# A graph network's message stage: one chunk's addition of two parts moves from VectorE to GpSimd

## The chip, the core and the metric

The kernel runs on one core of a Trainium2 chip. The core has five engines that run side by side and meet only at semaphores: TensorE (PE, matmuls; PEld is its loading of weights), VectorE (DVE), ScalarE (ACT), GpSimd (POOL) and SyncE (SP). The metric is the device time of the whole kernel in microseconds; lower is better.

## The reference

Two graph layers on 2,500 nodes and 82,500 edges sorted by receiver. The change lies in the first one, which sends a message along each edge and sums them by receiver:

```python
sh1 = sqrt(3) * edge_vectors / (r + 1e-09)
h = silu(edge_lengths_embedding @ fc_w1 / sqrt(NB))
w = (h @ fc_w2 / sqrt(NH)).reshape(-1, NPATH, MUL)      # 5 paths of 64
s = node_features[:, :MUL][sender]
v = node_features[:, MUL:].reshape(-1, MUL, 3)[sender]
dot = einsum('eui,ei->eu', v, sh1)
crs = cross(v, sh1[:, None, :])
m0 = (w[:, 0] * s + w[:, 3] * dot * inv_sqrt3) * inv_sqrt2
m1 = (w[:, 1, :, None] * s[:, :, None] * sh1[:, None, :] + w[:, 2, :, None] * v
      + w[:, 4, :, None] * crs * inv_sqrt2) * inv_sqrt3
agg0 = segment_sum(m0, receiver) / 16
agg1 = segment_sum(m1, receiver) / 16
```

Two linear maps, the residual and a layer norm follow, and then an edge attention layer with a feed-forward part.

## The kernel before

Stages follow one another: tables, messages, order, project, attend, output. The change is inside `stage_messages`. Edges lie in chunks of 128 (one edge per partition), and four chunks make a super-chunk. A step handles one super-chunk for one window of 128 nodes. Loops run over turns of `TURN` = 4 steps (u = 0 to 3), and the number of turns is read from a table; here 164 steps run, 41 turns. In each step i:

- GpSimd copies four columns of sender numbers into `idx` (`senders`, line 482) and issues four indirect gathers of node rows into `feat` (line 489), three steps ahead of their use. The copy for the next gather stands between the second and the third gather of a step, and waits for `m_prod`, VectorE's count of finished steps.
- ScalarE scales each chunk's rows by the three vector components into `vsh` (line 525), and applies the silu (line 511).
- TensorE, in order: `weights` of the next step (four pairs of matmuls into `ps_w`, line 555), for even u a `hidden_pair` for two later steps (line 546), and then the sum by receiver. For each chunk c the one-hot matrix `hot` is multiplied with the parts of `msg` into `ps_a` (lines 573, 575 and 578). A message row has three parts of 256 columns, and the parts are summed in PSUM by separate matmuls. For chunk 3 (`ADDED`) the first part's matmul (line 578) is left out, because its columns have been added into the second part beforehand. TensorE starts step i when VectorE has finished it (`m_prod`), and counts `m_used` at the end.
- VectorE: waits for `m_used` (TensorE's step i-2), makes `hot` by comparing two SBUF tiles (line 102), adds the last finished `ps_a` into `sums` (line 596), makes dot and cross products from `vsh` (lines 619 to 624, each with two SBUF inputs), then multiplies the parts with the weights in PSUM (lines 629, 631, 634 and 639). Between 634 and 639 stands the addition of the two parts of chunk 3 (line 637), in place in SBUF. Line 639 counts `m_prod`.

`ps_w` has one buffer; `hot`, `msg` and `ps_a` have two; `feat` and `vsh` four. Each engine does its instructions in program order.

Of the kernel before, what the change touches and what calls it, by code (L numbers as in the profile page):

```python
# [22 lines left out]
ALU = mybir.AluOpType  # L23
# [6 lines left out]
MUL = 64  # L30
D = 4 * MUL
# [24 lines left out]
TURN = 4  # L56
# [10 lines left out]
ADDED = 3  # L67
# [30 lines left out]
def one_hots(dve, g, out, sc, w):  # L98

    nodes = g.iota_node[:, bass.ds(w * (P // 2), P)].rearrange("p (a n) -> p a n", a=1).broadcast_to([P, CHUNKS, P])  # L100
    receivers = g.rec[:, bass.ds(sc * CHUNKS, CHUNKS), 0:1].broadcast_to([P, CHUNKS, P])
    return dve.tensor_tensor(out, nodes, receivers, ALU.is_equal)  # L102
# [313 lines left out]
def stage_messages(nc, g):  # L416
    with ExitStack() as ctx:
        def sb(name, shape, dt=F32):
            return ctx.enter_context(nc.sbuf_tensor(name, shape, dt))
# [8 lines left out]
        msg = sb("msg", [P, 2, CHUNKS, 3 * D + 1])  # L428
# [11 lines left out]
        m_cross = ctx.enter_context(nc.semaphore("m_cross"))  # L440
        m_dot = ctx.enter_context(nc.semaphore("m_dot"))
        m_prod = ctx.enter_context(nc.semaphore("m_prod"))
        m_plain = ctx.enter_context(nc.semaphore("m_plain"))
        m_used = ctx.enter_context(nc.semaphore("m_used"))
        m_clear = ctx.enter_context(nc.semaphore("m_clear"))
        m_acc = ctx.enter_context(nc.semaphore("m_acc"))
# [27 lines left out]
        @block.gpsimd  # L474
        def _(pool):
            turns = pool.value_load(g.turns[0:1, 0:1], min_val=0, max_val=MAX_TURNS)

            def senders(i, u):

                sc, _w = step_of(nc, pool, g.code, i)  # L480
                pool.wait_ge(m_prod, i + 1)
                pool.tensor_copy(idx[:, u, :], g.src_i[:, bass.ds(sc * CHUNKS, CHUNKS)]).then_inc(m_idx, 1)

            def gather(i, u):

                pool.wait_ge(m_idx, i + 1)
                pool.sem_inc(g.asked, 1)
                for c in range(CHUNKS):
                    pool.indirect_dma_start(  # L489
                        out=feat[:, u, c, 0, :, :].rearrange("p a b -> p (a b)"), out_offset=None, in_=g.x_rows,  # L490
                        in_offset=bass.IndirectOffsetOnAxis(ap=idx[:, u, c:c + 1], axis=0),
                    ).then_inc(m_snd[u], 16)
                    if c == 1:
                        senders(i + 1, (u + 1) % TURN)

            pool.sem_inc(m_idx, 1)
            senders(1, 1)
            for u in range(1, TURN - 1):
                gather(u, u)
            with pool.Fori(0, turns) as t:  # L500
                for u in range(TURN):
                    gather(t * TURN + u + TURN - 1, (u + TURN - 1) % TURN)

        @block.scalar
        def _(act):
# [30 lines left out]
        @block.tensor  # L536
        def _(pe):
            turns = pe.value_load(g.turns[0:1, 0:1], min_val=0, max_val=MAX_TURNS)

            def hidden_pair(u, landed):  # L540

                pe.wait_ge(m_emb[0], landed)
                pe.wait_ge(m_emb[1], landed)
                for step in range(2):
                    rows = slice(step * NH, (step + 1) * NH)
                    pe.matmul(ps_h[:, step, 0:SUPER // 2], g.w1[rows, :], emb[rows, u // 2 % 2, :], start=True, stop=True,  # L546
                              skip_group_check=True).then_inc(m_hps, 1)

            def weights(i, u):

                pe.wait_ge(m_hid, i + 1)
                for c in (0, 2, 1, 3):
                    half, at = c // 2, (c % 2) * P
                    rows = slice(half * NH, (half + 1) * NH)
                    mm = pe.matmul(ps_w[:, c, 0:NPATH * MUL], hid[rows, u % 2, at:at + P], g.w2[rows, half, :],  # L555
                                   start=True, stop=True, skip_group_check=True)
                    mm.then_inc(m_w, 1)

            hidden_pair(0, 16)
            weights(0, 0)  # L560
            pe.wait_ge(m_clear, 2)
            with pe.Fori(0, turns) as t:
                for u in range(TURN):
                    i = t * TURN + u

                    pe.wait_ge(m_prod, i + 1 + TURN)
                    weights(i + 1, u + 1)
                    if u % 2 == 0:
                        hidden_pair(u + 2, t * (16 * TURN // 2) + 16 * (u // 2 + 2))
                    out = ps_a[:, u % 2, :]  # L570
                    for c in range(CHUNKS):
                        rows = msg[:, u % 2, c]
                        pe.matmul(out[:, 0:D + 1], hot[:, u % 2, c, :], rows[:, 2 * D:3 * D + 1], start=(c == 0),  # L573
                                  stop=False, skip_group_check=True)
                        mm = pe.matmul(out[:, 0:D], hot[:, u % 2, c, :], rows[:, D:2 * D], start=False,  # L575
                                       stop=(c == ADDED), skip_group_check=True)
                        if c != ADDED:
                            pe.matmul(out[:, MUL:D], hot[:, u % 2, c, :], rows[:, MUL:D], start=False, stop=False,  # L578
                                      skip_group_check=True)
                    mm.then_inc(m_used, 1)  # L580

        @block.vector
        def _(dve):
# [15 lines left out]
            with dve.Fori(0, turns) as t:  # L599
                for u in range(TURN):  # L600
                    i = t * TURN + u
                    sc, w = step_of(nc, dve, g.code, i)
                    if u < 2:
                        _sc, w_before = step_of(nc, dve, g.code_before, i)
                    else:
                        w_before = earlier.pop(0)
                    if u == 0:
                        earlier = []
                    earlier.append(w)
                    v, f = vsh[:, u], feat[:, u]  # L610
                    at = lambda row, part: v.offset + row * D + part * MUL
                    cut = lambda offset, step: bass.AP(v.tensor, offset, [v.ap[0], [3 * D, CHUNKS], [step, 2], [1, MUL]])
                    dot = f[:, :, 1, 0, :]

                    dve.wait_ge(m_used, i + 1)
                    one_hots(dve, g, hot[:, u % 2], sc, w)
                    add_sums(i, u, w_before)
                    dve.wait_ge(m_vsh, i + 1)
                    dve.tensor_tensor(dot, v[:, :, 0, 1, :], v[:, :, 1, 2, :], ALU.add).then_inc(m_dot, 1)
                    dve.tensor_tensor(f[:, :, 1, 1, :], v[:, :, 2, 2, :], v[:, :, 1, 3, :], ALU.subtract)  # L620
                    dve.tensor_tensor(f[:, :, 1, 2:4, :], cut(at(0, 3), D - 2 * MUL), cut(at(2, 1), MUL - 2 * D),
                                      ALU.subtract).then_inc(m_cross, 1)
                    dve.wait_ge(m_dot, i * 2 + 1)
                    dve.tensor_tensor(dot, dot, v[:, :, 2, 3, :], ALU.add).then_inc(m_dot, 1)

                    m = msg[:, u % 2, :, 0:3 * D].rearrange("p c (a b d) -> p c a b d", a=3, b=4)
                    wt = ps_w[:, :, 0:NPATH * MUL].rearrange("p c (a b) -> p c a b", a=NPATH)
                    dve.wait_ge(m_w, i * CHUNKS + CHUNKS)
                    dve.tensor_tensor(m[:, :, 0, 1:4, :], wt[:, :, 4:5, :].broadcast_to([P, CHUNKS, 3, MUL]),  # L629
                                      v[:, :, :, 0, :], ALU.mult)  # L630
                    dve.tensor_tensor(m[:, :, 1, 1:4, :], wt[:, :, 2:3, :].broadcast_to([P, CHUNKS, 3, MUL]),  # L631
                                      f[:, :, 0, 1:4, :], ALU.mult).then_inc(m_plain, 1)
                    dve.wait_ge(m_cross, i + 1)
                    dve.tensor_tensor(m[:, :, 2, 1:4, :], wt[:, :, 3:4, :].broadcast_to([P, CHUNKS, 3, MUL]),
                                      f[:, :, 1, 1:4, :], ALU.mult)
                    dve.wait_ge(m_plain, i + 1)
                    dve.tensor_tensor(m[:, ADDED, 1, 1:4, :], m[:, ADDED, 1, 1:4, :], m[:, ADDED, 0, 1:4, :], ALU.add)
                    dve.wait_ge(m_dot, i * 2 + 2)
                    dve.tensor_tensor(m[:, :, 1:3, 0, :], wt[:, :, 0:2, :], f[:, :, :, 0, :],  # L639
                                      ALU.mult).then_inc(m_prod, 1)  # L640
            for k in range(2):
                i = turns * TURN + k
# [1636 lines left out]
```

## Time and profile before

| | us |
|---|---|
| median of three runs | 2517.49 |
| lowest and highest | 2517.22, 2518.3 |
| the profiled execution | 2514.42 |
| its span, first to last instruction | 2512.5 |

| engine | busy us | share of the span |
|---|---|---|
| PE | 2002.2 | 80% |
| DVE | 2215.8 | 88% |
| ACT | 1521.9 | 61% |
| POOL | 1643.3 | 65% |

The shares are averages over stages with different limits. The message stage takes about the first 45% of the span, up to about 1120 us. In a timeline row the first number is the start, the second the duration, and the bracket the idle time before the instruction with what ended it. An instruction's duration and the distance to the next start are not the same: neighbours overlap at their ends. "issue" means that nothing which the profile shows was waited for.

### The profile page before, as it was taken

Reading aid. Unit: us, or ns where it says so; the run is one execution under the profiler, and the core shown is the slowest. Engines: PE = TensorE matmul, PEld = TensorE weight load, DVE = VectorE, ACT = ScalarE, POOL = GpSimd, SP = SyncE. Lnnn points to the kernel's source line nnn. Section 1 sums busy time; section 2 is a strip of 40 time slices with the busy share of each in tenths; the row PEclk is TensorE's granted clock in tenths of the full one; section 3 lists DMA queues with packets and bytes.
Section 4 is the critical chain, followed back from the end, with each engine's and each line's share of the span. In section 5 each row is a group of like instructions: output and inputs, shape, how many; then the busy total and the mean of one; then the engine's idle time right before and its main releaser. Section 6 shows DMA issues by size and latency. Waiting matters only on the chain. (4 is left out here: it accounts for less than half of the span.)

```text
span 2512.5 us, 41314 instructions
## 1 busy us (share of the span) xinstructions
PE 2002.2 (80%) x9319; PEld 1523.9 (61%) x9319; DVE 2215.8 (88%) x3579; ACT 1521.9 (61%) x4291; POOL 1643.3 (65%) x1808
## 2 busy tenths in 40 slices
PE   3999999999999999985994367767677677776776
PEld 2777777777777777762331356656566565565665
DVE  7999999999999999984554699999999999999994
ACT  5788777788777788762332345545545455454554
POOL 5666666666666666654221777777777777777773
PEclk7999999999999999996997688888888888788888
DMA  6222222222222222256986677777777777777771
GB/s 213 80 84 83 84 84 82 82 85 84 81 85 83 82 86 80 84 148 150 256 251 199 190 204 204 201 206 202 206 202 202 206 202 205 203 204 204 204 200 49
DMA packets 157414, 379.08 MB, mean 151 GB/s; under 512 B 47810, under 2 KB 63298, under 8 KB 157186
## 3 DMA queue, kind: packets, MB, share of 16 engines
q0 software_dynamic: 100544, 309.00, 43.6%
q1 hardware_dynamic: 44946, 68.53, 9.3%
q10 hardware_dynamic: 11904, 1.34, 0.4%
q14 instruction: 15, 0.12, 0.0%
q8 instruction: 5, 0.08, 0.0%
HBM read 353.36 MB, written 37.07 MB: 155 GB/s over the span
## 5 line engine op out<-in xcount | busy, mean ns | idle before, releaser
L1363 POOL DMA_INDIRECT kv_e<-kv_rows,edge x752 | 716.5, 953 | 231.9 <-issue 211.5
L489 POOL DMA_INDIRECT feat<-in_x_rows,idx x664 | 672.2, 1012 | 212.7 <-issue 211.4
L525 ACT ACTIVATE vsh<-feat,rec_a 128x256 f32<-128x256 f32 x1980 | 806.7, 496 | 7.4 <-DMA feat<-in_x_rows,idx 7.4
L1546 PE MATMUL ps_sum<-kv_e,ident 128*128 128x264 f32 x1504 | 455.1, 468 | 277.8 <-DVE kv_e L1783 277.6
L1546 PEld LDWEIGHTS ps_sum<-kv_e,ident 128*128 128x128 f32 x1504 | 347.4, 236 | 372.0 <-DVE kv_e L1783 297.4
L573 PE MATMUL ps_a<-msg,hot 128*128 128x257 f32 x1312 | 408.9, 393 | 0.0
L575 PE MATMUL ps_a<-msg,hot 128*128 128x256 f32 x1312 | 390.4, 379 | 0.0
L555 PE MATMUL ps_w<-w,hid 64*128 64x320 f32 x1320 | 224.6, 459 | 61.2 <-DVE msg L639 60.2
L575 PEld LDWEIGHTS ps_a<-msg,hot 128*128 128x128 f32 x1312 | 248.5, 189 | 36.3
L573 PEld LDWEIGHTS ps_a<-msg,hot 128*128 128x128 f32 x1312 | 221.9, 189 | 63.4 <-issue 63.4
L1421 ACT ACTIVATE acc<-ps_sum 128x264 f32 x95 | 37.1, 390 | 337.0 <-DVE kept L1788 336.3
L578 PE MATMUL ps_a<-msg,hot 128*128 128x192 f32 x984 | 240.0, 325 | 0.0
L1750 DVE TENSOR_TENSOR kv_e<-kv_e,ps_query 128x2048 f32<-128x2048 f32 x94 | 214.5, 2282 | 22.1 <-DMA kv_e<-kv_rows,edge 22.1
L1757 DVE TENSOR_TENSOR kv_e<-kv_e,ps_query 128x2048 f32<-128x2048 f32 x94 | 214.4, 2281 | 7.0 <-issue 6.9
L1783 DVE TENSOR_TENSOR kv_e<-kv_e,ps_query 128x1024 f32<-128x1024 f32 x188 | 220.2, 1211 | 0.3 <-ACT ps_query L1435 0.3
L1760 DVE TENSOR_REDUCE score<-kv_e 128x64 f32<-128x2048 f32 x94 | 214.9, 2286 | 3.2
L555 PEld LDWEIGHTS ps_w<-w,hid 64*128 64x128 f32 x1320 | 115.8, 187 | 146.8 <-issue 120.9
L578 PEld LDWEIGHTS ps_a<-msg,hot 128*128 128x128 f32 x984 | 186.7, 190 | 26.1
L511 ACT ACTIVATE hid<-ps_h 128x256 f32<-128x256 f32 x165 | 61.5, 373 | 211.4 <-PE ps_h L546 211.4
L102 DVE TENSOR_TENSOR hot<-iota_node,rec 128x512 f32 x164 | 113.6, 693 | 74.4 <-PE ps_a L575 64.0
L629 DVE TENSOR_TENSOR msg<-ps_w,vsh 128x768 f32<-128x768 f32 x164 | 155.4, 947 | 1.2 <-PE ps_w L555 1.2
L631 DVE TENSOR_TENSOR msg<-ps_w,feat 128x768 f32<-128x768 f32 x164 | 154.8, 944 | 0.0
(420 smaller groups left out, 3214.3 us busy)
## 6 DMA issues: line engine op xcount, KB each, us to landing
ef<-in_ef_t SPq DMA_DIRECT2D x84, 256.0 KB, 4.4
kv_e<-kv_rows,edge POOLq DMA_INDIRECT x752, 3.7
rows_e<-rows SPq DMA_DIRECT2D x41, 272.0 KB, 3.0
feat<-in_x_rows,idx POOLq DMA_INDIRECT x664, 2.8
rows_e<-in_ef_t SPq DMA_DIRECT2D x1, 7446.0 KB, 26.7
kv_rows<-kv SPq DMA_DIRECT2D x20, 260.0 KB, 2.5
rows_e<-in_ef_t SPq DMA_DIRECT2D x1, 3706.0 KB, 14.4
x<-x_rows SPq DMA_DIRECT2D x23, 128.0 KB, 3.7
```

Source lines behind the costliest of these rows:

```text
L489: pool.indirect_dma_start(out=feat[:, u, c, 0, :, :].rearrange("p a b -> p (a b)"), out_offset=None, in_=g.x_rows, in_offset=bass.Indirect ...
L525: ins = act.activation(vsh[:, u % TURN, c, j, :, :], feat[:, u % TURN, c, 0, :, :], ACT.Copy, scale=rec_a[:, u % 2, c, 1 + j:2 + j])
L555: mm = pe.matmul(ps_w[:, c, 0:NPATH * MUL], hid[rows, u % 2, at:at + P], g.w2[rows, half, :], start=True, stop=True, skip_group_check=True)
L573: pe.matmul(out[:, 0:D + 1], hot[:, u % 2, c, :], rows[:, 2 * D:3 * D + 1], start=(c == 0), stop=False, skip_group_check=True)
L575: mm = pe.matmul(out[:, 0:D], hot[:, u % 2, c, :], rows[:, D:2 * D], start=False, stop=(c == ADDED), skip_group_check=True)
L578: pe.matmul(out[:, MUL:D], hot[:, u % 2, c, :], rows[:, MUL:D], start=False, stop=False, skip_group_check=True)
L1363: pool.indirect_dma_start(out=kv[:, u, s, :], out_offset=None, in_=g.kv_rows, in_offset=bass.IndirectOffsetOnAxis(ap=edge[:, u, s, DH + 1: ...
L1546: mm = pe.matmul(out, g.ident[:], kv[:, u, s, D:], start=(s == 0), stop=False, skip_group_check=True)
L1750: dve.tensor_tensor(rows, rows, part.broadcast_to([P, SLOTS, HEADS, DH]), ALU.add).then_inc(v_own, 1)
L1757: dve.tensor_tensor(rows, rows, ps_q[:, u, 1:2, :].broadcast_to([P, SLOTS, D]), ALU.mult).then_inc(v_own, 1)
L1760: dve.tensor_reduce(s, rows.rearrange("p s (h d) -> p s h d", h=HEADS), AX.X, ALU.add).then_inc(v_own, 1)
L1783: dve.tensor_tensor(vals, vals, by[:, slots].broadcast_to([P, HALF, HEADS, DH]), ALU.mult).then_inc(v_msg, 1)
```

## The change

The addition of the two parts of chunk 3 is taken from VectorE. GpSimd does it, directly behind its copy of the next senders, on the `msg` buffer of the step whose products have just been counted. A semaphore `m_added` counts it, and TensorE waits for it before chunk 3's matmuls. `m_plain`, on which VectorE waited before its addition, goes.

```diff
+            def add_parts(u):
+                rows = msg[:, u % 2, ADDED]
+                pool.tensor_tensor(rows[:, D + MUL:2 * D], rows[:, D + MUL:2 * D], rows[:, MUL:D],
+                                   ALU.add).then_inc(m_added, 1)
-            def gather(i, u):
+            def gather(i, u, made=None):
...
                     if c == 1:
                         senders(i + 1, (u + 1) % TURN)
+                        if made is not None:
+                            add_parts(made)
...
-                    gather(t * TURN + u + TURN - 1, (u + TURN - 1) % TURN)
+                    gather(t * TURN + u + TURN - 1, (u + TURN - 1) % TURN, made=u)
...
                         rows = msg[:, u % 2, c]
+                        if c == ADDED:
+                            pe.wait_ge(m_added, i + 1)
...
-                                      f[:, :, 0, 1:4, :], ALU.mult).then_inc(m_plain, 1)
+                                      f[:, :, 0, 1:4, :], ALU.mult)
...
-                    dve.wait_ge(m_plain, i + 1)
-                    dve.tensor_tensor(m[:, ADDED, 1, 1:4, :], m[:, ADDED, 1, 1:4, :], m[:, ADDED, 0, 1:4, :], ALU.add)
```

## Rows read from the trace of the kernel before

**Rows 1.** The page's 40 slices: VectorE's busy tenths and TensorE's granted clock
```profile
DVE  7999999999999999984554699999999999999994
PEclk7999999999999999996997688888888888788888
```

**Rows 2.** Groups, 100 to 1000 us: line, engine, operation, names, shapes, count, busy, mean, idle
```profile
L489 POOL DMA_INDIRECT feat<-in_x_rows,idx x554 | 560.8, 1012 | 177.0 <-issue 177.0
...
L482 POOL COPY idx<-src_i 128x4 int32 x138 | 52.0, 377 | 111.1 <-DVE msg L639 111.1
...
L637 DVE TENSOR_TENSOR msg<-msg 128x192 f32<-128x192 f32 x139 | 48.0, 345 | 0.0
```

**Rows 3.** Waits, 100 to 1000 us: who waited for whom, total us, times, longest
```profile
POOL idx L482 <- DVE msg L639: 111.1, 138, 1.6
...
DVE hot L102 <- PE ps_a L575: 53.5, 69, 0.9
...
PE ps_w L555 <- DVE msg L639: 48.0, 69, 0.7
```

**Rows 4.** Timeline of VectorE and TensorE, 804 to 826 us: start, duration, engine, line
```profile
805.83 0.70 DVE L102 TENSOR_TENSOR hot<-iota_node,rec 128x512 f32 x1 [0.92 <-PE ps_a L575]
...
812.08 1.35 PE L555 MATMUL ps_w<-w,hid 64*128 64x320 f32 x8 [0.71 <-DVE msg L639]
...
812.13 0.69 DVE L102 TENSOR_TENSOR hot<-iota_node,rec 128x512 f32 x1 [0.19 <-issue]
812.74 0.42 DVE L596 TENSOR_TENSOR sums<-sums,ps_a 128x257 f32 x1
813.08 0.42 DVE L619 TENSOR_TENSOR feat<-vsh 128x256 f32<-128x256 f32 x1
...
817.55 0.68 DVE L639 TENSOR_TENSOR msg<-ps_w,feat 128x512 f32<-128x512 f32 x1
...
818.42 1.35 PE L555 MATMUL ps_w<-w,hid 64*128 64x320 f32 x8
...
818.86 0.69 DVE L102 TENSOR_TENSOR hot<-iota_node,rec 128x512 f32 x1 [0.63 <-PE ps_a L575]
...
823.38 0.60 PE L573 MATMUL ps_a<-msg,hot 128*128 128x257 f32 x2
...
824.00 0.35 DVE L637 TENSOR_TENSOR msg<-msg 128x192 f32<-128x192 f32 x1
824.27 0.68 DVE L639 TENSOR_TENSOR msg<-ps_w,feat 128x512 f32<-128x512 f32 x1
...
825.08 1.35 PE L555 MATMUL ps_w<-w,hid 64*128 64x320 f32 x8 [0.68 <-DVE msg L639]
```

**Rows 5.** Groups of GpSimd, whole span: its one two-input instruction in fp32
```profile
L238 POOL TENSOR_TENSOR rec<-vec,inv_len 128x656 f32<-128x656 f32 x1 | 1.8, 1762 | 13.3 <-DVE inv_len L399 13.3
```

**Rows 6.** Timeline of GpSimd, 812 to 826 us, and the copy's durations, 60 to 1120 us
```profile
812.16 0.71 POOL L482 COPY idx<-src_i 128x4 int32 x1 [1.59 <-DVE msg L639]
...
818.44 0.18 POOL L482 COPY idx<-src_i 128x4 int32 x1 [0.66 <-DVE msg L639]
819.13 1.27 POOL L489 DMA_INDIRECT feat<-in_x_rows,idx  x1 [0.50 <-issue]
...
825.16 0.43 POOL L482 COPY idx<-src_i 128x4 int32 x1 [0.67 <-DVE msg L639]
...
L482 POOL COPY idx<-src_i x163: 183/186/710, 61.7 to 1117.6; 128x4 int32 x163
```

**Rows 7.** Timeline of GpSimd where its copy waits for nothing, 51 to 57 us
```profile
51.18 0.19 POOL L482 COPY idx<-src_i 128x4 int32 x1
51.53 0.97 POOL L489 DMA_INDIRECT feat<-in_x_rows,idx  x1 [0.16 <-POOL idx L482]
...
55.33 0.95 POOL L489 DMA_INDIRECT feat<-in_x_rows,idx  x1 [0.30 <-issue]
56.28 0.20 POOL L482 COPY idx<-src_i 128x4 int32 x1
```

## What the change was expected to do

> **What bounds the kernel now.** I read the page's slices first: VectorE is at nine tenths or more of nearly every slice of the message stage, and TensorE's granted clock is at its upper level there [rows 1]. The edit touches only this stage. Next come the groups of instructions and the waits of a stretch inside it, 100 to 1000 us: 138 steps in 900 us, so 6.52 us a step [rows 2]. The waits say that no engine alone is the bound: VectorE waits 53.5 us for TensorE, in 69 steps, and TensorE waits 48.0 us for VectorE, in 69 steps [rows 3]. They take turns. By the code both start step after step together: VectorE's step i+1 needs TensorE's step i-1 done, and TensorE's step i needs VectorE's step i done.
>
> The timeline shows which half lies on the path [rows 4]. TensorE's steps with u = 0 and 2 also make a hidden pair and are long: start at 812.08, next start at 818.42, 6.34 us, and it didn't wait there. VectorE's step beside it (812.13 to 817.55 + 0.68 = 818.23) is done early, and VectorE then waits 0.63 us, until 818.86. Its next step (818.86 to 824.27 + 0.68 = 824.95) runs beside a short step of TensorE, which waits 0.68 us for it and starts at 825.08. So the path of a pair of steps is: long TensorE step to VectorE's start, 818.86 - 812.08 = 6.78; VectorE's step, 6.09; hand-over 0.13; together 13.00 us, the distance of 812.08 and 825.08. The stage has 164 steps, 82 pairs, 41 turns of two pairs. Half of VectorE's steps are on the path; the others have 0.63 or 0.92 us to spare before VectorE's next start, but only about 0.2 us before TensorE's (818.23 against 818.42).
>
> **What goes.** The add of line 637 lasts 345 ns, but VectorE's instructions overlap at their ends, and from its start to the next is 824.27 - 824.00 = 0.27 us [rows 2, 4]. It goes from all 164 steps and counts in the 82 on the path: 82 x 0.27 = -22.1 us. TensorE's short step has 0.68 us of waiting there, so it covers that. The wait on m_plain went with it and shows no time of its own.
>
> **What comes on GpSimd.** The trace has one two-input instruction of GpSimd in fp32: 1.762 us for 656 elements a partition [rows 5]; the copy of 4 elements takes 0.183 us when nothing holds it [rows 6]. A line through both gives 2.41 ns an element, and 192 elements give 0.183 + 0.463 = 0.65 us. In proportion to the elements alone it would be 0.52; with a fixed part of 0.4 and the rest by the elements 0.80. I take 0.65, since the copy is the nearest thing in size, and keep 0.5 to 0.85 for the range. The Trainium skill (GPSIMD Engine Reference, section Elementwise — side-by-side cycle accounting) puts such an add at about 2.6 cycles an element against one on VectorE; by it alone the 192 elements would be 0.42 us plus dispatch, inside my range.
>
> Is there room for it on GpSimd? Run free, one of its steps takes 56.28 - 51.18 = 5.10 us [rows 7]. In the steady stretch it idles 111.1 us in 138 steps, 0.81 us a step [rows 3]. The add with 0.65 us fits, with 0.16 us left. What queues behind it is the issue of gathers three and four of the step and the first two of the next. A gather is three steps ahead of its use, and ScalarE waited for none in this stretch, so a delay of 0.65 us there costs nothing.
>
> **TensorE's new wait** stands before the fourth chunk. The chunk begins 823.38 - 818.42 = 4.96 us after the step's start, 5.15 us after VectorE's last product [rows 4]. The add should be done 1.0 to 1.5 us after that product. Behind the wait are two matmuls and the next step's weights; it should cost nothing, at most some issue time, and on the long steps each 0.05 us would be 4 us in all. I put it at 0 and keep 4 for the range.
>
> **What VectorE loses to the add.** This term decides, and the trace shows it only from one side. GpSimd's copy lasts 0.18 us when it starts in VectorE's idle time (818.44). When it starts during the one-hot comparison, which reads two tiles of SBUF, it lasts until that is over: 0.71 us from 812.16, 0.43 from 825.16. The gather from 819.13, beside the comparison of 818.86, takes 1.27 us where the free ones take 0.95 to 0.97 [rows 6, 7]. So VectorE's instructions with two SBUF inputs hold GpSimd's reads off. Nothing here shows the opposite, as no GpSimd instruction here reads for long while such a one of VectorE is due. Bounds: nothing, or the whole add. The Trainium skill (SBUF — State Buffer, section Who interferes with whom) calls it one lock on a shared read interface: whichever starts first has it for its whole instruction, and the other stands still. The trace agrees with the half of it that it can show. I take the full stall, because the hold-off seen is complete and not a slowing; without it the sum would end at the first rival's time.
>
> Placed by the clock, E being VectorE's last product of a step: the copy starts at E + 0.21 (818.23, 818.44), the add runs from E + 0.39 to E + 1.04.
> - Steps off the path (812.13): the comparison has begun, the copy ends 0.74 after its start, the add runs until 1.39, and line 619, two SBUF inputs, was due at 0.95 (813.08). Stall 0.44, and less 0.27 saved this step ends 0.17 later. That is within the 0.2 us before TensorE's next start.
> - The path's step with 0.63 us of idle time: now due at E + 0.46. If the add comes first, the stall is 1.04 - 0.46 = 0.58; if the comparison does, 0.44 as above. 0.07 us lies between the two cases.
> - The path's step with 0.92: due at E + 0.75, stall 0.29.
>
> A turn loses 0.73 to 0.87 us on the path. If the handing over takes as little as between two of VectorE's own instructions, which overlap by 0.08 us, each of two stalls is up to 0.08 shorter: 0.57 to 0.87, middle 0.72. Less 2 x 0.27 = 0.54 that is 0.18 a turn, x 41 = +7 us; with a little for the new wait, +8. So the edit moves an instruction that cost 0.27 off VectorE, and puts one of 0.65 in VectorE's way.
>
> **Sum.** The profiled execution took 2514.42 us (span 2512.5). With +8 it would be 2522.4; the runs' median lies 3.1 above the profiled one, and the forecast is 2517.5 + 8 = 2525.5. The add's length moves two stalls a turn: 0.5 instead of 0.65 is -0.30 x 41 = -12 us, 0.85 is +16. Own range 2509 to 2545.
>
> **Rivals.** Changes of under 0.2% (5 us) are about what a measurement here can't tell from none.
> 1. VectorE isn't held by the add (or only in its first moments). For: in the trace gathers read while VectorE works, and none of its instructions shows a longer duration. Against: the hold-off of the copy, which needs an arbiter of some kind, and the reads of gathers and copies are short. Then only -22.1 counts: 2495.
> 2. Slower, GpSimd as the bound. Its step is 5.10 free, plus the 0.19 by which the copy (mean 377 against 186 ns) and 4 x 0.06 by which the gathers (mean 1.01 against 0.95 free) are held now [rows 2, 6, 7], 5.53, plus the add. Beyond 6.52 - 5.53 = 0.99 us for the add with its own waiting, GpSimd sets the period. If the add takes 0.85 and waits for half a comparison (0.3), a step is 6.68, 0.16 more, x 164 = +26: 2543. Against: the add mostly follows a copy that has waited already.
> 3. The stalls come out equal to the gain, 0.27 each: no change, 2517. It needs an add of about 0.55, or the comparison ahead each time and a short hand-over.
>
> **How the numbers follow.** Full stall and net slower, the forecast: 0.38. Rival 3: 0.22. Rival 1: 0.27, and 0.06 for a stall with a short add that still leaves a gain. Rival 2: 0.07. So faster 0.33, same 0.22, slower 0.45. The range must reach the first rival and nearly the second: 2494 to 2541.
>
> **What the profile would show.** The copy followed at once by a GpSimd add of about 0.65 us. Under the forecast: lines 619 and 102 start late or last longer, by 0.3 to 0.6 us, VectorE idle or stretched beside each add, and TensorE's wait for line 639 remains. Under rival 1: their durations unchanged, the pair at 12.73 us. Under rival 2: the wait of GpSimd's copy for line 639 gone. The wait before the fourth chunk should not appear among TensorE's waits; if it does, or if line 637's 0.27 isn't fully on the path, this is wrong.

## The result and the profile after

The changed kernel takes 2497.39 us (median of 8 runs, 2494.11 to 2498.9), the kernel before 2516.97 (median of 8, 2515.34 to 2520.61). The ratio is 0.992, 95% interval 0.991 to 0.9931: 19.6 us faster. The forecast of 2525.5, slower, was wrong. The time is that of the first rival (2495), but the reason that this rival gave doesn't hold: VectorE is held by GpSimd's add, only not where it counts.

The waits of the changed kernel, 100 to 1000 us (who waited for whom, total us, times, longest), answer to [rows 3]:

```profile
DVE hot L102 <- PE ps_a L585: 57.0, 71, 0.8
...
PE ps_w L563 <- DVE msg L647: 30.2, 71, 0.5
POOL idx L482 <- DVE msg L647: 28.9, 71, 0.4
```

TensorE's wait for VectorE fell from 48.0 us in 69 steps to 30.2 in 71. GpSimd's idle time before its copy fell from 111.1 us to 28.9, so GpSimd is nearly full. No wait of TensorE for the add appears. The groups of the same stretch (line, engine, operation, count, busy, mean ns, idle) answer to [rows 2]; line 629 is line 619 of before, line 487 the new add:

```profile
L102 DVE TENSOR_TENSOR hot<-iota_node,rec 128x512 f32 x142 | 99.0, 697 | 61.8 <-PE ps_a L585 57.0
...
L487 POOL TENSOR_TENSOR msg<-msg 128x192 f32<-128x192 f32 x141 | 82.7, 586 | 0.0
L629 DVE TENSOR_TENSOR feat<-vsh 128x256 f32<-128x256 f32 x141 | 73.8, 524 | 0.0
L630 DVE TENSOR_TENSOR feat<-vsh 128x256 f32<-128x256 f32 x141 | 58.1, 412 | 0.0
```

Lines 629 and 630 do the same amount of work. One takes 524 ns in the mean, the other 412. The timeline of VectorE and GpSimd (start, duration) shows why, and it answers to [rows 4, 6]:

```profile
604.39 0.69 DVE L102 TENSOR_TENSOR hot<-iota_node,rec 128x512 f32 x1
604.52 0.61 POOL L482 COPY idx<-src_i 128x4 int32 x1 [0.41 <-DVE msg L647]
605.00 0.41 DVE L606 TENSOR_TENSOR sums<-sums,ps_a 128x257 f32 x1
605.10 0.59 POOL L487 TENSOR_TENSOR msg<-msg 128x192 f32<-128x192 f32 x1
605.34 0.64 DVE L629 TENSOR_TENSOR feat<-vsh 128x256 f32<-128x256 f32 x1
605.90 0.41 DVE L630 TENSOR_TENSOR feat<-vsh 128x256 f32<-128x256 f32 x1
...
609.76 0.67 DVE L647 TENSOR_TENSOR msg<-ps_w,feat 128x512 f32<-128x512 f32 x1
610.65 0.18 POOL L482 COPY idx<-src_i 128x4 int32 x1
610.80 0.59 POOL L487 TENSOR_TENSOR msg<-msg 128x192 f32<-128x192 f32 x1
611.23 0.72 DVE L102 TENSOR_TENSOR hot<-iota_node,rec 128x512 f32 x1 [0.79 <-PE ps_a L585]
611.86 0.41 DVE L606 TENSOR_TENSOR sums<-sums,ps_a 128x257 f32 x1
612.20 0.41 DVE L629 TENSOR_TENSOR feat<-vsh 128x256 f32<-128x256 f32 x1
...
623.98 0.69 DVE L102 TENSOR_TENSOR hot<-iota_node,rec 128x512 f32 x1 [0.81 <-PE ps_a L585]
```

In the step from 604.39, which is off the path, the add begins at 605.10 and line 629 takes 0.64 us instead of 0.41. Its successor starts 0.56 us after it instead of 0.33: a stall of 0.23. It is over 0.46 us after the add's start (605.10 to 605.90 less the 0.34 that line 629 needs), although the add lasts 0.59. In the path's step (from 611.23) the add begins at 610.80, while VectorE waits for TensorE, and the comparison lasts 0.72 instead of 0.69: 0.03 us of stall. A pair of steps is 623.98 - 611.23 = 12.75 us, where it was 13.02 (line 102 starts at 779.79 and at 805.83, 26.04 for a turn of two pairs): 0.27 less, the whole of the add that was removed.

The stage as a whole, by the first and last start of line 102 in its steady part: 63.6 to 1111.3 us before, 62.6 to 1088.8 after, 21.5 us shorter. The two profiled executions differ by 16.4 only (2514.42 and 2498.03), as the stages behind took some 6 us longer in this one; the eight executions of each kernel spread over some 5 us, and the medians differ by 19.6.

### The profile page after: what moved, and what is told of

Its sections match the earlier page's. It is cut to its first block and busy times, and to the rows that moved or that the text cites. A ratio compares the mean times of both kernels' runs of the same rounds, so it can differ in the third digit from the quotient of the medians.

```text
span 2496.1 us, 41355 instructions
## 1 busy us (share of the span) xinstructions
PE 2003.5 (80%) x9319; PEld 1523.6 (61%) x9319; DVE 2195.9 (88%) x3415; ACT 1522.5 (61%) x4291; POOL 1746.7 (70%) x1972
## 5 line engine op out<-in xcount | busy, mean ns | idle before, releaser
L495 POOL DMA_INDIRECT feat<-in_x_rows,idx x664 | 685.3, 1032 | 178.1 <-issue 174.3
```

Source lines behind the costliest of these rows:

```text
L495: pool.indirect_dma_start(out=feat[:, u, c, 0, :, :].rearrange("p a b -> p (a b)"), out_offset=None, in_=g.x_rows, in_offset=bass.Indirect ...
```

## The experiments

Theory: the period of a pair is set by TensorE's long step and the VectorE step behind it. GpSimd's add does hold VectorE's instructions with two SBUF inputs while it reads, but in the path's steps it reads in VectorE's idle time. Main rival: the add doesn't hold VectorE at all. A second one: all steps of VectorE count alike.

### Only half of the adds moved

```diff
-                        if made is not None:
+                        if made is not None and made % 2 == 0:
                             add_parts(made)
...
-                        if c == ADDED:
-                            pe.wait_ge(m_added, i + 1)
+                        if c == ADDED and u % 2 == 0:
+                            pe.wait_ge(m_added, t * 2 + u // 2 + 1)
...
+                    if u % 2 != 0:
+                        dve.wait_ge(m_cross, i * 2 + 2)
+                        dve.tensor_tensor(m[:, ADDED, 1, 1:4, :], m[:, ADDED, 1, 1:4, :], m[:, ADDED, 0, 1:4, :],
+                                          ALU.add)
```

> GpSimd makes the add only for the steps with u = 0 and 2, whose VectorE work runs beside a short TensorE step (the path); VectorE keeps its own add at u = 1 and 3. Theory (only the path's steps count, and GpSimd's add falls into VectorE's idle time there): all of the gain stays, 2497 +-3 us, and line 619's counterpart lasts 0.41 us in every step of VectorE that follows its own add. Rival (every step's 0.27 us counts by itself, the period being a mean of all): half of the gain, 2507.

The second kernel is the same with 1 in place of 0, so that the other half moves:

> GpSimd makes the add only for u = 1 and 3, VectorE keeps it at u = 0 and 2. Theory: the path's VectorE steps still have their 0.27 us, so there is next to no gain: 2516 +-4 us. Rival (every step counts alike): 2507. If the add moved off VectorE did its good by something else, for instance by the time at which GpSimd issues its gathers, the time is below 2510.

Measured: u = 0 and 2 moved, 2495.81 us (2494.12 to 2498.76; ratio 0.9914, 0.9897 to 0.993). The other two moved, 2519.01 (ratio 1.0004, 0.9995 to 1.0014), against 2518.23 before. Half of the edit brings all of the gain, and the other half nothing: what VectorE saves beside a long TensorE step is only longer idle time. The second rival is out.

One detail of my expectation was wrong. The add for u = 0 or 2 is made right after that step's products, thus beside VectorE's next step, which is one off the path. So it is here that line 629 is held, in half of its executions. Groups of the first kernel, 100 to 1000 us:

```profile
L629 DVE TENSOR_TENSOR feat<-vsh 128x256 f32<-128x256 f32 x141 | 74.1, 526 | 0.0
...
L487 POOL TENSOR_TENSOR msg<-msg 128x192 f32<-128x192 f32 x70 | 41.0, 585 | 0.0
L648 DVE TENSOR_TENSOR msg<-msg 128x192 f32<-128x192 f32 x71 | 24.3, 342 | 0.0
```

and of the second, whose adds all fall before a path's step:

```profile
L629 DVE TENSOR_TENSOR feat<-vsh 128x256 f32<-128x256 f32 x138 | 57.6, 418 | 0.0
...
L487 POOL TENSOR_TENSOR msg<-msg 128x192 f32<-128x192 f32 x70 | 40.9, 584 | 0.0
```

### No addition at all

```diff
-                        if made is not None:
-                            add_parts(made)
...
-                        if c == ADDED:
-                            pe.wait_ge(m_added, i + 1)
```

> Leaves the addition of chunk 3's two parts out altogether, on both engines, and TensorE's wait for it. Theory (the add on GpSimd costs the path nothing, only 0.22 us off it): 2496 +-3 us, as the changed kernel. Rival (a part of the stall I forecast is still paid on the path): faster by 5 us or more, 2491 or less. The stretched duration of the first product line behind add_sums (0.63 us in every second step of the changed kernel) goes back to 0.41 in all, if it is GpSimd's add that holds it.

Measured: 2495.71 us (2495.03 to 2498.0; ratio 0.9908, 0.9892 to 0.9925), 1.7 us from the changed kernel's median and 3 us by the ratios, within the intervals. The stage, from the first to the last start of line 102, is 1025.0 us long here (63.6 to 1088.6) and 1026.2 in the changed kernel. So of the 30 us (0.72 x 41) that I had forecast as a stall on the path at most 1 or 2 are paid. The group of the line that was held (625 here) is back at its length, so it was GpSimd's add that held it:

```profile
L625 DVE TENSOR_TENSOR feat<-vsh 128x256 f32<-128x256 f32 x141 | 58.9, 418 | 0.0
```

### The price of GpSimd's add alone

```diff
+        spare = sb("spare_m", [P, 768])
...
             def add_parts(u, i):
+                pool.wait_ge(m_added, i + 1)
+                pool.tensor_tensor(spare[:, 0:192], g.iota_node[:, 0:192], g.iota_node[:, 192:384],
+                                   ALU.add).then_inc(m_added, 1)
```

VectorE's own add stays, and TensorE has no wait.

> VectorE keeps its add of chunk 3 and GpSimd makes one of the same size besides, behind the copy, of other SBUF data into a tile that nobody reads. This is GpSimd's price alone. Theory (an add of GpSimd reads for 0.46 us, holds VectorE 0.22 us in the steps off the path, and on the path meets its idle time): with the steps off the path no shorter by 0.27, they end 0.22 later than before, and the idle times of 0.63 and 0.92 shrink to 0.41 and 0.70, of which the add's reading ends at 0.83: up to 0.42 and 0.13 a turn, 0 to 22 us slower than before, 2518 to 2540. Rival (it costs nothing): 2517.

Measured: 2532.21 us (2530.98 to 2534.12; ratio 1.0062, 1.0046 to 1.0079), 14.9 us slower than before. This is a stall of the kind that my prediction had put into the changed kernel. Timeline of VectorE and GpSimd:

```profile
604.46 0.59 POOL L488 TENSOR_TENSOR spare_m<-iota_node 128x192 f32<-128x192 f32 x1
604.80 0.79 DVE L102 TENSOR_TENSOR hot<-iota_node,rec 128x512 f32 x1 [0.70 <-PE ps_a L584]
...
617.75 0.58 POOL L488 TENSOR_TENSOR spare_m<-iota_node 128x192 f32<-128x192 f32 x1
617.91 0.98 DVE L102 TENSOR_TENSOR hot<-iota_node,rec 128x512 f32 x1 [0.52 <-PE ps_a L584]
```

The comparison lasts 0.79 and 0.98 us in the two path's steps of a turn, where 0.69 is its own: 0.10 + 0.29 = 0.39 a turn, x 41 = 16 us. The idle times are 0.70 and 0.52. In the changed kernel, whose steps beside them are 0.27 shorter, they are 0.79 and 0.81, and that is enough: no more than 0.03 of stall is left. So the removed instruction pays twice: once on the path, and once by the cover that it makes for its successor on the other engine. The main rival is out.

### The add later in GpSimd's order

```diff
                         senders(i + 1, (u + 1) % TURN)
-                        if made is not None:
-                            add_parts(made)
+                    if c == 3 and made is not None:
+                        add_parts(made)
```

> GpSimd makes the add behind the fourth gather of the step instead of behind the copy, about 3 us after VectorE's last product, when VectorE's instructions have one input in PSUM. Theory: no instruction of VectorE is stretched, and the path is as short: 2497 +-3 us. Rival (the add must come early, since TensorE waits for it at the fourth chunk 5 us after the product): TensorE shows a wait for line 487, some us to 20 slower.

Measured: 2566.24 us (2563.79 to 2569.48; ratio 1.0186, 1.0169 to 1.0203). My expectation was wrong by 69 us, and its rival's reason too: TensorE's waits show none for line 487. Timeline, first an add off the path, then one on it:

```profile
603.62 0.94 DVE L641 TENSOR_TENSOR msg<-ps_w,feat 128x768 f32<-128x768 f32 x1
603.67 0.60 POOL L487 TENSOR_TENSOR msg<-msg 128x192 f32<-128x192 f32 x1
...
607.19 0.69 DVE L102 TENSOR_TENSOR hot<-iota_node,rec 128x512 f32 x1 [1.17 <-PE ps_a L585]
...
608.80 1.12 DVE L631 TENSOR_TENSOR feat<-vsh 128x512 f32<-128x512 f32 x1
609.40 0.97 POOL L487 TENSOR_TENSOR msg<-msg 128x192 f32<-128x192 f32 x1
609.84 0.81 DVE L634 TENSOR_TENSOR feat<-feat,vsh 128x256 f32<-128x256 f32 x1
610.58 0.94 DVE L639 TENSOR_TENSOR msg<-ps_w,vsh 128x768 f32<-128x768 f32 x1
```

Beside an instruction of VectorE with one input in PSUM neither is stretched (0.94 and 0.60). On the path the add comes 3 us after the last product, but VectorE began its step 1.2 us late, as it does after a long TensorE step, and so is still at lines 631 and 634. Both are stretched (1.12 instead of 0.68, and 0.81 instead of 0.41), and the add too (0.97). From the comparison's start to line 639 are 3.39 us; without an add there are 2.54 (600.21 to 602.75 in the same timeline). The stall is 0.85 us, less 0.27 saved 0.58, x 82 = 47.6 us; measured 48.0.

The same edit with `c == 2`, behind the third gather:

> GpSimd makes the add behind the third gather, about 1.5 to 2 us after VectorE's last product; in the path's steps VectorE is then at its dot and cross products, each with two SBUF inputs. Theory (what an add costs is set by what VectorE does in that moment; behind the fourth gather it cost 0.85 us of the path's step): stretched products in the path's steps again, at least 0.4 us of them, so 2530 to 2570 us. Rival (a late add costs because it delays the gathers behind it): slower than the changed kernel by the same 70 us without stretched products.

Measured: 2565.91 us (2565.64 to 2567.29; ratio 1.0195). As expected, stretched products again (timeline, a path's step):

```profile
607.17 0.86 DVE L629 TENSOR_TENSOR feat<-vsh 128x256 f32<-128x256 f32 x1
607.78 0.69 POOL L487 TENSOR_TENSOR msg<-msg 128x192 f32<-128x192 f32 x1
607.95 0.81 DVE L630 TENSOR_TENSOR feat<-vsh 128x256 f32<-128x256 f32 x1
```

The loss is 0.45 + 0.40 = 0.85 us again. The waits show no wait of ScalarE for a gather, so the rival is out. How the stall comes about isn't shown: line 629 by its own 0.41 us would have ended at 607.58, 0.20 us before the add's row begins, and was still stretched. The start of a GpSimd row is thus not a sure mark of when it begins to hold VectorE.

One add costs 0.85 us between two such instructions, and 0.23 when it comes ahead of them. The same instruction on the same engine thus gives -20 or +48 us by its place.

### The new wait, reading or writing, and a longer add

With the add of the spare data in the new add's place, VectorE's left out, and no wait of TensorE:

> GpSimd makes an add of the same size behind the copy, but of other SBUF data into a tile that nobody reads, and TensorE doesn't wait for it; the addition of chunk 3 is left out. Theory (the new wait of TensorE is free): 2496 +-3 us, as the changed kernel. Rival (the wait costs issue time on the long steps): 2 to 8 us faster than the changed kernel.

Measured: 2499.31 us (2496.64 to 2500.73; ratio 0.9927), 0.3 above the expected range and not faster than the changed kernel. Nothing shows that the wait costs time.

The next run has a memset in the add's place, again without TensorE's wait:

```diff
-                pool.tensor_tensor(rows[:, D + MUL:2 * D], rows[:, D + MUL:2 * D], rows[:, MUL:D],
-                                   ALU.add).then_inc(m_added, 1)
+                pool.memset(spare[:, 0:576], 0.0).then_inc(m_added, 1)
```

> In the add's place GpSimd makes a memset of 576 elements, of about the same length, that reads no SBUF; the addition of chunk 3 is left out. Theory (it is GpSimd's reading that holds VectorE's instructions with two SBUF inputs): the first product line behind add_sums lasts 0.41 us in all steps, none 0.63. Rival (any work of GpSimd on SBUF holds it): 0.63 in every second step again. Time in both cases 2496 +-4 us.

Measured: 2495.07 us (2494.44 to 2496.89). Groups, 100 to 1000 us:

```profile
L487 POOL MEMSET spare_m<- 128x576 f32 x142 | 81.6, 575 | 0.0
L629 DVE TENSOR_TENSOR feat<-vsh 128x256 f32<-128x256 f32 x142 | 59.5, 419 | 0.0
```

A memset as long as the add holds nothing. It is the reading that does. So says the Trainium skill (SBUF — State Buffer, section Who interferes with whom): a VectorE instruction with two SBUF inputs contends with a GpSimd instruction that reads SBUF, and not with one that only writes. This run and the one with one input in PSUM agree with it. The section also has one instruction hold the other off for its whole length. Here the traces leave a question. By the rows, line 629 was held until 0.46 us after the start of an add of 0.59, which leaves 0.13; whether GpSimd lets go before its row ends, or VectorE's row begins before it reads, the rows can't tell. But line 631, which had started 0.6 us ahead of the add, was stretched as the add began, and that doesn't fit a rule by which whichever starts first holds the other off to its own end.

The kernel without TensorE's wait again, with 384 elements in place of 192:

> As the run without TensorE's wait, but GpSimd's add has 384 elements instead of 192: about 0.4 us longer. Theory (the add is free only as far as VectorE's idle time of 0.8 us covers it): the steps off the path are held 0.4 us more, end later, the idle time on the path shrinks to 0.4 us, and the add reads until 1.2 us after the product: a stall of 0.5 to 0.8 us on each of 82 path steps, 2535 to 2565 us. Rival (an add behind the copy is covered whatever its size up to 1 us): 2500.

Measured: 2551.41 us (2549.66 to 2552.12; ratio 1.0116, 1.0101 to 1.0132 against 2522.26 in the same set). Timeline:

```profile
599.21 0.99 POOL L488 TENSOR_TENSOR spare_m<-iota_node 128x384 f32<-128x384 f32 x1
599.40 1.35 DVE L102 TENSOR_TENSOR hot<-iota_node,rec 128x512 f32 x1 [0.55 <-PE ps_a L584]
```

The comparison takes 1.35 us, 0.66 more than its own. It is held until 0.85 us after the start of an add of 0.99, so again until 0.14 before the add's row ends. The add is free only as far as the idle time covers it.

### Using the rest of the waiting

At u = 0 and 2 VectorE makes its dot and cross products ahead of its wait for TensorE, and ScalarE makes `vsh` of these steps ahead of the silu. `receivers()` is the wait for `m_used`, line 102 and `add_sums`:

```diff
+                    if u % 2 == 1:
+                        receivers()
                     dve.wait_ge(m_vsh, i + 1)
...
                     dve.tensor_tensor(dot, dot, v[:, :, 2, 3, :], ALU.add).then_inc(m_dot, 1)
+                    if u % 2 == 0:
+                        receivers()
...
-                if not first:
+                if not first and u % 2 == 1:
                     silu(i, u)
...
-                if first:
+                if first or u % 2 == 0:
                     silu(i, u)
```

With GpSimd's adds for u = 0 and 2 alone:

> GpSimd adds for u = 0 and 2 alone (as in the run with the path's steps); besides, at u = 0 and 2 VectorE makes its dot and cross products before it waits for TensorE (its idle 0.4 to 0.8 us), and ScalarE makes vsh of these steps before the silu, so that it is there in time. Theory (the path is TensorE's long step plus VectorE's step behind it; what moves ahead of the wait leaves the path): up to the 0.4 us a pair that TensorE still waits for VectorE, x 82 = 33 us; 2465 to 2480. Rival (VectorE's two steps, 5.82 and 6.09 + 0.22 with hand-overs, are then the bound, or ScalarE is): 2480 to 2495.

On the kernel before:

> The kernel before with the same reordering alone (VectorE keeps all its adds). VectorE's pair is then 2 x 6.09 and hand-overs, about 12.3 to 12.5 us, against 13.0 before: 2465 to 2485. It tells whether moving the add to GpSimd is still worth anything once the waiting of both engines is gone.

On the changed kernel:

> The changed kernel with the same reordering. GpSimd's add behind every copy now meets VectorE's dot and cross products in the path's steps instead of idle time; where an add met those it cost 0.85 us a pair of steps. Theory: 2490 to 2510, clearly slower than the same with GpSimd's add at u = 0 and 2 alone. Rival (the idle time is large enough to take the stall too): as that one, within 5 us.

Measured, against 2522.26 us before in this set: 2503.19 (ratio 0.9925, 0.9912 to 0.9939), 2497.5 (0.9906, 0.989 to 0.9921) and 2496.47 (0.9903, 0.9888 to 0.9918). The first two are 23 and 12 us slower than the ranges that I had given them. The third is inside its range, but I had expected it to be clearly slower than the first, and it is 6.7 us faster. By the time of the whole kernel none is clearly ahead of the changed kernel. The waits of the first one, 100 to 1000 us, have a new entry:

```profile
ACT vsh L533 <- DMA feat<-in_x_rows,idx: 71.9, 70, 1.4
```

ScalarE waits for the gathers, which it didn't before; the other two show the same (69.0 and 70.9 us). Whether that limits anything isn't shown, as in none of the three does VectorE or TensorE show a wait for ScalarE.

Worth noting is the second kernel: the reordering alone brings the kernel before at least as far as the change does, and adding the change to it brings nothing that these runs can tell. In the message stage alone the two go further. From the first to the last start of line 102 there are 1017.3 us (63.3 to 1080.6) and 1016.1 (61.9 to 1078.0), against 1026.2 in the changed kernel and 1047.7 before; the first has 1026.7. In these executions the stages behind took 6 to 8 us longer than in the changed kernel's. That, and why the third doesn't pay for adds that last 0.83 us in the mean, I didn't follow up.

## Why the prediction was wrong

- **What bounds the stage: right.** The pair as 6.78 + 6.09 + 0.13, with VectorE's 0.27 on the path in half of the steps. The pair is shorter by 0.27, the stage by 21.5 us against 22.1 forecast for this term, and the two half edits show it directly.
- **The add's length, room on GpSimd, the new wait: right or near.** 0.586 us in the mean against 0.65. An element costs (990 - 586) / 192 = 2.1 ns by the run with 384 elements, where I had 2.41 (the line through my two rows gives 1.579 us / 652 = 2.42). GpSimd had 28.9 / 141 = 0.20 us a step left, forecast 0.16. No run shows a cost of the wait.
- **"What VectorE loses to the add": the step that failed.** That a stall exists was right: 0.23 us off the path. Its sizes weren't. I let the add hold VectorE for its whole 0.65 us, where by the rows it holds it for 0.46: the add is 0.06 shorter, and the last 0.13 of its row hold nothing. From this followed a stall of 0.44 off the path, which more than ate the saved 0.27 and made these steps 0.17 later; the idle time on the path then shrank to 0.46 in one step of a turn, and two stalls of 0.44 to 0.58 and 0.29 came out. With 0.46 the same working gives 0.74 + 0.46 - 0.95 = 0.25 off the path, less than is saved, and reading on the path that ends at E + 0.83 (610.80 + 0.46, E = 610.43), against VectorE's start at E + 0.80. What was left of 0.73 to 0.87 us a turn is about 0.03.
- **The idle times, a second part of the same term.** They were unequal before (0.63 and 0.92) and became equal (0.79 and 0.81), which I hadn't foreseen. With a hold of 0.46 and the idle times as I had them, one step a turn would still be held from E + 0.65 to E + 0.85: 0.20 x 41 = 8 us. So of the forecast stall of 0.72 x 41 = 30 us some 21 go by the shorter hold and 8 by the idle times. The rows show where these come from. The steps off the path began 0.60 and 0.86 us after the start of the last product before them (824.27 to 824.87, 811.27 to 812.13), and now begin 0.76 and 0.72 after it (603.63 to 604.39, 616.40 to 617.12). Why those gaps changed is open.
- **The allowance for hand-over** shortened each stall by at most 0.08 us. It pointed the right way and was too small, against the 0.13 that the rows show.
- **The first rival** had the right time with the wrong reason, and in part by luck, as 8 us of it hang on the evened idle times: the kernel with both adds, and the longer add, show stall in the open: 15 us, and 29 although that kernel has VectorE's add no more (its ratio is 1.0116, against 0.9927 with the short add, some 48 us). Its weight against it, the copy's hold-off in [rows 6], was the right reading; what I missed is that a hold is harmless where the held engine is idle anyway.
- **The second rival**, GpSimd as the bound, had no part. **The third**, stalls equal to the gain, was near for the steps off the path (0.23 against 0.27); on the path it needed a shorter idle time than there was.

What stays open: why an add between two of VectorE's two-input instructions costs 0.85 us, nearly twice the 0.46 for which it holds one that comes behind it, and stretches itself to 0.97; and whether 0.46 is how long the add reads, or only how the rows lie.

## What to carry to other kernels

Where two engines take turns at being late, find which steps of which engine lie on the path; half an edit may bring all of its gain, and an engine's idle time in the others can hide a moved instruction. An instruction on GpSimd that reads SBUF belongs where VectorE waits or reads PSUM. Before trusting a place, lay its start and the time for which it holds VectorE against VectorE's next instruction with two SBUF inputs, for the path's steps and the others, and carry a range of that time through the whole sum: where a stall sets in at a threshold, its ends decide more than its middle.

## What was not expected of the hardware

GpSimd's add of 192 fp32 elements lasts 0.586 us and one of 384 0.99 us; VectorE is held until 0.46 us after the start of the first and 0.85 after that of the second, both 0.13 or 0.14 before the end of the add's row. A memset of the same length holds it not at all. VectorE and GpSimd can both be stretched by one meeting (0.44 and 0.40 us on VectorE's two instructions, 0.38 on GpSimd's one), which a plain turn for the one that came first would not give.
